# Two-layer residual recurrence: layer 1's products ordered by chunks, chunk 3 converted in step 10, block 1's input turned within the steps, weights scaled on ScalarE

## The diff under test

- Layer 1's products are placed by single pairs (m, k), two to a step, in an order by chunks k: chunk 3 is first read in step 12, where it was step 11.
- ScalarE converts chunk 0 of x1 behind step 4 instead of 3, and chunk 3 behind step 10 instead of 9; it scales the fourth group of the input behind step 5 instead of 10. GpSimd's order and some of VectorE's places follow.
- Before the first step, VectorE transposes three eighths of block 1's input instead of all of it; the rest, its conversions and its layer 0 move behind the first steps. That layer 0 runs in passes (high by high, low weight, low input), eight products in each of steps 3 to 8.
- ScalarE scales Wx and Wh into fp32 scratch, chunk by chunk, and VectorE makes the low parts with one subtraction per chunk instead of four fused operations.

The diff, cut to its core (the tables are followed by loops that allow several entries for a step, which are left out):

```diff
-        SUM_AT = {0: (3, 1), 3: (0, 0), 4: (0, 1), 7: (1, 0), 9: (1, 1), 11: (2, 0), 12: (2, 1), 15: (3, 0)}
-        SCALE_OUT_EARLY_AT, SCALE_OUT_LATE_AT = {2: (0, 0), 4: (1, 0), 5: (1, 1), 6: (2, 0), 8: (3, 0)}, {2: (0, 1), 6: (2, 1), 8: (3, 1)}
-        TURN_IN_EARLY_AT, TURN_IN_LATE_AT = {11: (0, 0), 12: (0, 1), 13: (1, 0), 15: (2, 0)}, {14: (1, 1)}
-        X_SCALE_AT = {0: 0, 1: 1, 2: 2, 10: 3}
-        X1_HIGH_AT = {3: 0, 6: 1, 8: 2, 9: 3}
-        XS_HIGH_AT = {8: 0, 11: 1, 13: 2, 14: 3}
+        SUM_AT = {0: ((3, 1),), 3: ((0, 0),), 4: ((0, 1),), 7: ((1, 0),), 8: ((1, 1),), 11: ((2, 0),), 12: ((2, 1),),
+                  15: ((3, 0),)}
+        SCALE_OUT_EARLY_AT = {2: ((0, 0),), 4: ((1, 0),), 5: ((1, 1),), 6: ((2, 0),), 8: ((3, 0),), 9: ((3, 1),)}
+        SCALE_OUT_LATE_AT = {2: ((0, 1),), 6: ((2, 1),)}
+        TURN_IN_EARLY_AT = {0: ((2, 3, 0),), 3: ((2, 3, 1),), 11: ((3, 0, 1),), 12: ((3, 1, 0),), 13: ((3, 1, 1),),
+                            15: ((3, 2, 1),)}
+        TURN_IN_LATE_AT = {10: ((3, 0, 0),), 14: ((3, 2, 0),)}
+        X_SCALE_AT = {0: ((2, 0),), 1: ((2, 1),), 2: ((2, 2),), 5: ((2, 3),)}
+        X1_HIGH_AT = {4: 0, 6: 1, 8: 2, 10: 3}
+        XS_HIGH_AT = {9: ((2, 0),), 11: ((2, 1),), 13: ((2, 2),), 14: ((2, 3),)}
...
-        FIRST_UNITS_AT = {3: (0, 1), 4: (2, 3), 5: (4, 5), 6: (6,), 7: (7,)}
-        FIRST_TURN_EARLY_AT, FIRST_TURN_LATE_AT = {0: (0, 0), 1: (1, 0), 2: (2, 0), 3: (3, 0), 9: (3, 1)}, {0: (0, 1), 1: (1, 1), 2: (2, 1)}
-        FIRST_X1_HIGH_AT, FIRST_XS_HIGH_AT = {5: 0, 7: 1, 8: 2, 10: 3}, {10: 0, 12: 1, 13: 2, 14: 3}
-        LAYER0_UNITS = [(m, half) for m in range(FC) for half in range(2)]
-        LAYER1_UNITS = [(0, 0), (1, 0), (2, 0), (0, 1), (1, 1), (3, 0), (2, 1), (3, 1)]
+        FIRST_TURN_IN_EARLY_AT = {0: ((1, 1, 1),), 1: ((1, 3, 0),), 2: ((2, 0, 1),), 3: ((2, 2, 0),), 4: ((2, 2, 1),),
+                                  7: ((2, 3, 0),), 13: ((3, 0, 0),), 15: ((3, 2, 0),)}
+        FIRST_TURN_IN_LATE_AT = {0: ((1, 2, 0), (1, 2, 1)), 1: ((1, 3, 1), (2, 0, 0)), 2: ((2, 1, 0), (2, 1, 1)), 7: ((2, 3, 1),),
+                                 13: ((3, 0, 1), (3, 1, 0)), 14: ((3, 1, 1),), 15: ((3, 2, 1),)}
+        FIRST_X1_HIGH_AT = {7: 0, 8: 1, 9: 2, 10: 3}
+        FIRST_XS_HIGH_AT = {0: ((1, 0),), 1: ((1, 1), (1, 2)), 2: ((1, 3),), 11: ((2, 0),), 12: ((2, 1),), 13: ((2, 2),), 14: ((2, 3),)}
+        LAYER0_ORDER = [(m, k) for m in range(FC) for k in range(FC)]
+        LAYER1_ORDER = [(0, 0), (0, 1), (1, 0), (1, 1), (2, 0), (2, 1), (0, 2), (1, 2), (0, 3), (1, 3), (3, 0), (3, 1),
+                        (2, 2), (2, 3), (3, 2), (3, 3)]
+        LAYER1_AT = {8 + s: LAYER1_ORDER[2 * s:2 * s + 2] for s in range(8)}
+        FIRST_LAYER1_AT = {9: LAYER1_ORDER[0:2], 10: LAYER1_ORDER[2:5], 11: LAYER1_ORDER[5:7], 12: LAYER1_ORDER[7:9],
+                           13: LAYER1_ORDER[9:12], 14: LAYER1_ORDER[12:14], 15: LAYER1_ORDER[14:16]}
...
                     x1_sum(i + 1, 0, 1 - par)
                     x1_low(i + 1, 0, 1 - par)
                     x1_sum(i + 1, 1, 1 - par)
+                if turn:
+                    scale_in(i + 2, 3, par)
+                if prod:
                     x1_sum(i + 1, 2, 1 - par)
                     x1_low(i + 1, 1, 1 - par)
+                    x1_low(i + 1, 2, 1 - par)
+                    x1_sum(i + 1, 3, 1 - par)
                 if turn:
                     xs_low(i + 2, 0)
                 if prod:
-                    x1_low(i + 1, 2, 1 - par)
-                    x1_sum(i + 1, 3, 1 - par)
                     x1_low(i + 1, 3, 1 - par)
-                if turn:
-                    scale_in(i + 2, 3, par)
                 if turn:
                     for grp in range(1, NG):
                         xs_low(i + 2, grp)
...
             def wx_low(k):
-                low_part(WX, wx_raw, wx_hi, wx_lo, k, wx_hi_ready, wx_ready)
+                dve.wait_ge(wx_hi_ready, k + 1)
+                dve.wait_ge(wx_scaled_ready, k + 1)
+                v.tensor_tensor(wx_lo[:, k, :], wx_scaled[:, k, :], wx_hi[:, k, :], ALU.subtract).then_inc(wx_ready, 1)
             def wh_low(k):
-                low_part(WH, wh_raw, wh_hi, wh_lo, k, wh_hi_ready, wh_ready)
+                dve.wait_ge(wh_hi_ready, k + 1)
+                dve.wait_ge(wh_scaled_ready, k + 1)
+                v.tensor_tensor(wh_lo[:, k, :], wh_scaled[:, k, :], wh_hi[:, k, :], ALU.subtract).then_inc(wh_ready, 1)
...
+                link(v.tensor_tensor(first_down[:], wh_down, cond_down, ALU.mult))
+                wx_low(0)
+                wx_low(1)
...
+                wx_low(2)
+                wx_low(3)
+                for k in range(3, 6):
+                    bound(1, k)
+                first_scale(1)
                 for k in range(FC):
                     wh_low(k)
-                    bound(1, 3 + k)
-                bound(1, 7)
-                first_scale(1)
-                for grp in range(NG):
-                    turn_whole(1, grp)
-                link(v.tensor_tensor(first_down[:], wh_down, cond_down, ALU.mult))
+                    if k < 2:
+                        bound(1, 6 + k)
+                turn_whole(1, 0)
+                turn_in(1, 1, 0)
...
+                    def wx_scale(k):
+                        a.activation(part_chunks(wx_scaled, k), raw_chunks(wx_raw, k), ACT.Copy,
+                                     scale=wx_up).then_inc(wx_scaled_ready, 1)
+                    def wh_scale(k):
+                        a.activation(part_chunks(wh_scaled, k), raw_chunks(wh_raw, k), ACT.Copy,
+                                     scale=wh_up).then_inc(wh_scaled_ready, 1)
...
                     x_abs_sum(1, 3)
+                    for k in range(FC):
+                        wx_scale(k)
                     act.wait_ge(scale_part[WH], UP_PART)
                     for k in range(FC):
                         wh_high(k)
+                        wh_scale(k)
                     for m in range(FC):
                         xw_out(0, m, 0)
-                    for grp in range(NG):
-                        xs_high(1, grp)
+                    x_abs_sum(2, 0)
...
-                return last
+            def product(m, k, w_h, w_l, v_h, v_l):
+                mm(mm_ps[m][:], w_l[:, k, cols(m)], v_h[:, k, :], start=(k == 0), stop=False)
+                mm(mm_ps[m][:], w_h[:, k, cols(m)], v_h[:, k, :], start=False, stop=False)
+                return mm(mm_ps[m][:], w_h[:, k, cols(m)], v_l[:, k, :], start=False, stop=(k == FC - 1))
...
+            def second_high(m):
+                if m == 0:
+                    pe.wait_ge(xs_hi_ready, 2 * NG)
+                pe.wait_ge(xw_ready, m + 1)
+                if m == FC - 1:
+                    pe.wait_ge(bound_part, 2 * BOUND_OPS + 4)
+                for k in range(FC):
+                    mm(mm_ps[m][:], w0_hi[:, k, cols(m)], xs_hi[:, k, :], start=(k == 0), stop=False)
+            def second_low_weight(m):
+                for k in range(FC):
+                    mm(mm_ps[m][:], w0_lo[:, k, cols(m)], xs_hi[:, k, :], start=False, stop=False)
+            def second_low_input(m):
+                if m == 0:
+                    pe.wait_ge(xs_lo_ready, 2 * NG)
+                for k in range(FC):
+                    last = mm(mm_ps[m][:], w0_hi[:, k, cols(m)], xs_lo[:, k, :], start=False, stop=(k == FC - 1))
+                last.then_inc(z_done, 1)
+            def second_layer0(s):
+                if s == 3:
+                    second_high(0)
+                    second_high(1)
+                if s == 4:
+                    second_high(2)
+                    second_low_weight(0)
+                if s == 5:
+                    second_low_input(0)
+                    second_low_weight(1)
+                if s == 6:
+                    second_low_input(1)
+                    second_low_weight(2)
+                if s == 7:
+                    second_low_input(2)
+                    second_high(3)
+                if s == 8:
+                    second_low_weight(3)
+                    second_low_input(3)
+            def layer1_product(n, m, k):
+                if k == 0:
+                    pe.wait_ge(zd_ready, (n * FC + m + 1) * 2)
+                if k == 0 and m == FC - 1 and n + 2 < NBLK:
+                    pe.wait_ge(bound_part, (n + 2) * BOUND_OPS + 4)
+                if m == 0:
                     pe.wait_ge(x1_hi_ready, n * FC + k + 1)
                     pe.wait_ge(x1_lo_ready, n * FC + k + 1)
-                if half == 0:
-                    pe.wait_ge(zd_ready, (n * FC + m + 1) * 2)
-                if half == 0 and m == FC - 1 and n + 2 < NBLK:
-                    pe.wait_ge(bound_part, (n + 2) * BOUND_OPS + 4)
-                last = product(m, half, wx_hi, wx_lo, x1_hi, x1_lo, x1_chunk if m == 0 else None)
-                if half:
+                last = product(m, k, wx_hi, wx_lo, x1_hi, x1_lo)
+                if k == FC - 1:
```

(193 more changed lines are left out.)

32 lines of the change are left out of this document (15 added, 17 removed).

## The computation

```python
def layer0(x, y, w):          # x 32 x 512 x 512, y 32 x 512, w 512 x 512
    ys = y / sqrt(512)
    d = rsqrt(einsum('bi,io->bo', ys * ys, w * w) + 1e-8)
    return einsum('bsi,io->bso', x * ys[:, None, :], w) * d[:, None, :]

def layer1(x, h0, Wx, Wh, b):
    xw = einsum('ntd,dh->nth', x, Wx) + b
    def step(h, xw_t):
        h = tanh(xw_t + h @ Wh)
        return h, h
    return swapaxes(scan(step, h0, swapaxes(xw, 0, 1))[1], 0, 1)

x = x + layer0(x, cond, w0)
out = x + layer1(x, cond, Wx, Wh, b)
```

## The kernel as it stood

| what | value |
|---|---|
| median of 3 runs | 1237.75 us (1236.24 to 1237.79) |
| profiled execution | 1237.04 us |
| span of its trace | 1235.2 us |
| mean granted TensorE clock | 0.992 |
| TensorE busy | 1161.5 us (94%) |
| VectorE busy | 1038.5 us (84%) |
| ScalarE busy | 746.4 us (60%) |
| GpSimd busy | 597.1 us (48%) |

### One profiled run, no edit

The page is one execution under the profiler, slowest core; times in us unless marked ns, Lnnn a source line. Parts: engine busy times, 40 slices in busy tenths (PEclk is TensorE's granted clock), DMA queues, the critical chain, the costliest instruction groups (busy, mean ns, idle before and its releaser), DMA issues.

```text
span 1235.2 us, 48503 instructions
## 1 busy us (share of the span) xinstructions
PE 1161.5 (94%) x19664; PEld 762.6 (62%) x19664; DVE 1038.5 (84%) x4467; ACT 746.4 (60%) x2853; POOL 597.1 (48%) x502
## 2 busy tenths in 40 slices
PE   7599999999999999999999999999999999999997
PEld 5256666666666666666666666666666666666664
DVE  6878888888888888888888888888888888888787
ACT  6565666556666656666655666655666655665542
POOL 0355555555455455455455455555555555545420
PEclk9899999999999999999999999999999999999999
DMA  9112332211333221333221233221233322131102
GB/s 205 37 24 48 71 71 62 62 49 41 71 70 70 54 63 32 66 71 71 53 68 35 58 71 70 59 65 37 53 71 70 71 54 53 38 70 37 37 24 49
DMA packets 140191, 73.44 MB, mean 59 GB/s; under 512 B 7232, under 2 KB 138432, under 8 KB 139968
## 3 DMA queue, kind: packets, MB, share of 16 engines
q1 hardware_dynamic: 139040, 70.22, 25.9%
q10 hardware_dynamic: 928, 0.13, 0.1%
HBM read 36.77 MB, written 33.55 MB: 57 GB/s over the span
## 4 chain that ended last, share of the span: by engine, by line
PE 58%; POOL 18%; ACT 13%; DVE 6%; issue 4%; DMA 0%; SPq 0%; POOLq 0%; DVEq 0%; ACTq 0%
PE rec_ps L1172 13%; PE rec_ps L1153 13%; PE mm_ps L1059 10%; PE mm_ps L1061 10%; PE mm_ps L1060 10%; POOL xs L318 6%; POOL x L332 6%; ACT x_hi L862 4%; ACT h_parts L874 3%; DVE pre_hi L735 3%; POOL xs_lo L324 3%; POOL x_lo L337 3%; ACT abs_out L844 1%; ACT x_t L855 1%; DVE pre L743 1%
## 5 line engine op out<-in xcount | busy, mean ns | idle before, releaser
L874 ACT ACTIVATE h_parts<-pre 128x64 f16<-128x64 f32 x1024 | 252.9, 247 | 352.5 <-DVE pre L743 348.7
L1153 PEld LDWEIGHTS rec_ps<-h_parts,wh_lo 128*128 128x128 f16 x8192 | 278.1, 96 | 199.3 <-ACT h_parts L874 99.1
L1153 PE MATMUL rec_ps<-h_parts,wh_lo 128*128 128x32 f16 x8192 | 292.6, 177 | 56.8 <-ACT h_parts L874 54.5
L1172 PE MATMUL rec_ps<-h_parts,wh_hi 128*128 128x64 f16 x8192 | 322.0, 193 | 0.7 <-issue 0.7
L735 DVE SCALAR_TENSOR_TENSOR pre_hi<-rec_ps,downs,xw 128x64 f32<-128x64 f32 x1022 | 243.1, 279 | 90.0 <-PE rec_ps L1172 67.0
L752 DVE TENSOR_TENSOR h_parts<-h_ps,h_parts 128x64 f16<-128x64 f32 x1022 | 219.3, 216 | 93.3 <-ACT h_ps L875 67.2
L1172 PEld LDWEIGHTS rec_ps<-h_parts,wh_hi 128*128 128x128 f16 x8192 | 271.0, 98 | 0.8 <-issue 0.8
L324 POOL TENSOR_TENSOR xs_lo<-xs,xs_hi 128x512 f16<-128x512 f32 x124 | 143.3, 1156 | 214.3 <-ACT xs_hi L834 214.3
L743 DVE SCALAR_TENSOR_TENSOR pre<-rec_ps,downs,pre_hi 128x64 f32<-128x64 f32 x1022 | 238.3, 275 | 0.0
L318 POOL TENSOR_TENSOR xs<-x_t,ys_unit 128x512 f32<-128x512 f32 x120 | 152.3, 1269 | 149.4 <-ACT x_t L855 148.3
L332 POOL TENSOR_TENSOR x<-zd,x_t 128x512 f32<-128x512 f32 x124 | 157.7, 1271 | 127.5 <-DVE zd L692 127.5
(11 more groups left out here) (123 smaller groups left out, 1071.5 us busy)
## 6 DMA issues: line engine op xcount, KB each, us to landing
out_dram<-y_rows SPq DMA_DIRECT2D x252, 128.0 KB, 2.4
x_rows<-in_x_dram SPq DMA_DIRECT2D x124, 256.0 KB, 5.5
x_rows<-in_x_dram SPq DMA_DIRECT2D x8, 128.0 KB, 3.8
w_raw<-in_L_cond_weight_dram SPq DMA_DIRECT2D x8, 128.0 KB, 4.6
wx_raw<-in_L_cond_Wx_dram SPq DMA_DIRECT2D x4, 256.0 KB, 7.0
wh_raw<-in_L_cond_Wh_dram SPq DMA_DIRECT2D x4, 256.0 KB, 9.9
out_dram<-y_rows SPq DMA_DIRECT2D x4, 64.0 KB, 1.8
out_dram<-y_rows SPq DMA_DIRECT2D x6, 32.0 KB, 1.6
```

What stands on the lines that cost most here:

```text
L874: a.activation(h_parts[:, HALVES[half], 0, :], pre[:, HALVES[half]], ACT.Tanh).then_inc(h_hi_ready[half], 1)
L1153: mm(rec_ps[half][:, m % 2, 1, 0:B], wh_lo[:, k, cols(m)], h_parts[:, k, 0, :], start=(m % 2 == 0 and k == 0), stop=False, skip_group_chec ...
L1172: last = mm(rec_ps[half][:, m % 2, :, 0:B], wh_hi[:, k, cols(m)], h_parts[:, k, :, :], start=False, stop=(m % 2 == 1 and k == FC - 1), ski ...
```

## A guess before measuring

The prediction took TensorE to set the pace, waiting only for ScalarE's state. It summed 43 us from the waits plus 7 at the start minus 2 given back to 48 us, forecasting 1190 us, range 1181 to 1203.

## Measured

Run time went down by 5.5%.

The changed kernel took 1168.14 us (median; 1166.94 to 1172.24) against 1237.70 us of the kernel before: 69.6 us less, a ratio of 0.9446 with a 95% interval of 0.9422 to 0.9471.

A forecast was written before the change was run, and what follows sets the result against it.

The forecast's parts named there:

- the main gain: Mid-run: converting chunks 0 and 3 behind the tanh removes nearly all 44.5 us of TensorE's waits for ScalarE, say 43.
- Chunk order: Layer 1: ordering products by chunk moves chunk 3's first use to step 12, near 566, so the later conversion suffices.
- The start: Before the first tanh: moving block 1's input conversions into the steps puts it near 50 us, not 57.3: 7 us.
- Blocks 0 and 1: Early blocks: spreading block 1's products over more steps may give back 2 us of the start's gain.
- The way to a slower result: Every block: VectorE or GpSimd delivers chunk 3 late, TensorE waits 1.8 us in each of 30: 1247 us; slower 0.04.

## Looking back

### Why the prediction was wrong

The prediction was 1190 us, between 1181 and 1203; measured were 1168.14 us. The direction and the mechanism of the main gain were right, and the gain was 69.6 us where 48 were forecast.

**The main cause, as forecast.** ScalarE works through its list in order, and in each block two conversions, of chunks 0 and 3 of layer 1's input, stood ahead of a tanh while their sums were still being made on GpSimd. TensorE waited for that tanh. Behind the tanh they stall nobody: a block took 36.72 us and takes 34.64 us. With both conversions put ahead of the tanh again, and GpSimd's order with them, blocks took 36.72 us and the kernel 1227.23 us. From block 2 on this gave 57.1 of the 65.4 us between the two traces.

One thing the prediction left out: for chunk 0 the conversion did not hold up the tanh alone. In the kernel before, the summing of a later input's magnitudes (`abs_out`) stood between the two:

```profile
585.75 0.63 ACT L862 ACTIVATE x_hi<-x 128x512 f16<-128x512 f32 x1 [1.09 <-POOL x L332]
586.28 0.61 ACT L844 ACTIVATE abs_out<-x_rows 128x512 bf16<-128x512 f32 x1
586.80 0.18 ACT L844 ACTIVATION_READ_ACCUMULATOR abs_out<-x_rows 128x1 f32 x1
586.90 0.24 ACT L874 ACTIVATE h_parts<-pre 128x64 f16<-128x64 f32 x1
```

Without it the tanh could have started at about 586.28, and TensorE, which started 0.29 us behind the start of the tanh (587.19 to 586.90), at about 586.57, in time for its next start at 586.67 (an estimate: the last product at 586.45 and 0.216). So moving that entry alone might have removed this wait as well; it was not run.

**The step that failed: the wait row taken as the price.** The prediction counted 43 us from the 44.5 us that the waits of TensorE showed. The 27 blocks 2 to 28 alone gave back 55.6 us, and block 29 and the end 1.5. With these 57.1 us in place of 43, the prediction's sum is 62 us and its forecast 1176, below its range. A wait of TensorE in front of the recurrence cost 0.27 us more than its row showed: with both conversions put back, the waits were 0.77 us per block and the block grew by 1.30 us; with chunk 3's alone, 0.39 and 0.66. Two parts are in the rows. A product of 512 columns lasts 0.38 us and the next one starts 0.216 us after it, so 0.16 us of delay lie under the last product, where the row shows TensorE busy. And the first 16 small products behind a wait take 0.51 us instead of 0.41. Two of the 57 waits lie in block 1; the other 55, 43.0 us in total, are by this worth 43.0 + 55 x 0.27 = 57.8 us (an estimate), and from block 2 on the traces show 55.6 + 1.5 = 57.1 us. The profile models the ends of products, so the 0.16 us is as it draws them; the 0.27 us is read from the length of the blocks. The Trainium skill, in TensorE: Matmul & The Clock Gate, section Single matmul latency, has a formula for a single bf16 product, by which one of 512 columns is estimated at (398 + 512) / 2.4 = 379 ns, and its section Step-by-step says that in a stream the drain of one product overlaps the fill of the next. The trace agrees, with 0.38 us for fp16 and a spacing of 0.216 us.

**Chunk order: right.** The prediction said that the order by chunks makes room for the later conversion. It had step 12 begin near 566; in the trace before, the products that start at 565.89 are those of step 11, and step 12's start at 568.05, so there was more room than it counted. With the old product order alone TensorE waited 0.38 us per block for the low part of chunk 3, and the kernel took 1184.91 us.

**GpSimd's order: needless for the gain.** With GpSimd's old order, the fourth scaling of the input late again and the first conversion of the scaled input a step earlier, the conversions of chunks 0 and 3 staying behind the tanh, the kernel took 1168.44 us. The new order only shortens the stall of chunk 3 where its conversion is early, from 2.52 to 1.21 us: 35.94 us a block with it, 36.72 without.

**The start: too small, and wrong in its parts.** The prediction gave 7 us to moving the conversions of block 1's input behind the first tanh, with 5 us of added scalings on ScalarE against it. The first tanh came 10.2 us earlier, at 47.05 instead of 57.27. With that input turned and converted before the first step again it still came at 50.43, so the move gave 3.4 us there, and 1171.25 us against 1168.14 for the kernel, which the intervals do not tell apart: in its trace blocks 0 and 1 took 77.47 us, 4.1 less than in the changed kernel's. In that run VectorE's transposes for block 1 begin at 43.98 instead of 48.61, 4.6 us earlier. VectorE's low parts of Wx and Wh, which come before them, take 0.65 to 0.69 us a chunk where the four fused operations took 1.13, over eight chunks about 3.7 us. GpSimd's four scalings run in a row, without the two subtractions of 1.15 us that stood between them, another 2.3 us. The 4.6 and the 2.3 make up the 6.8 us that are left, as far as the rows tell; how much each change behind them is worth by itself was not run.

**Blocks 0 and 1: right in size, by luck.** The prediction gave back 2 us for spreading block 1's products over more steps, which are steps of block 0; in the traces blocks 0 and 1 together lost 1.9 us. But block 0 took 43.20 us instead of 42.93, 0.3 more. The rest is block 1, at 38.34 instead of 36.74 although its own two conversions stalled no more. There ScalarE sat 2.56 us, ahead of a tanh, for an input load that landed at 94.1; TensorE waited 2.05 us, and its granted clock from 96 to 98 us was 0.50, the level of 1.2 GHz. With chunk 3's conversion alone early ScalarE sat 0.4 us there, the clock stayed at 1.00, and block 1 took 35.45 us. So this loss comes from a wait that the prediction did not name.

**The way to a slower result did not come.** VectorE is busy 88% of the span instead of 84%, and still TensorE waits for no engine between 100 and 1110 us: chunk 3's low part came 1.1 us before its first use.

### What to carry to other kernels

A wait in front of the engine that sets the pace is priced from start to start: take the spacing of the same instructions with and without the wait, not the idle time that the row shows. On an engine that works in order and feeds a recurrence, put work whose input may be late behind the step's own operation, and then order its readers so that it is still in time. When several parts of a change serve one wait, undo them one by one and together: here one of them was only worth something where another was missing.

### What the runs showed of the hardware

In the steady blocks a step is bound by TensorE at 2.16 us at a granted clock of 1.00 (600 to 635 us of the changed kernel): 0.41 us for 16 products of 32 columns, 0.46 for 16 of 64, and six of 512 at 0.216 each. A wait between products of 512 columns cost 0.16 us more than its row, one in front of the small products 0.27.
